# A graph network's row picking: four parts in place of five, and the two halves of the one-hots change engines

### What is the reference?

```python
def _nnconv(x, src, dst, edge_attr, ew, eb, rw, rb):
    W = (edge_attr @ ew + eb).reshape(edge_attr.shape[0], x.shape[1], rw.shape[1])
    xj = x[src]
    msg = jnp.einsum('ei,eio->eo', xj, W)
    agg = jax.ops.segment_sum(msg, dst, num_segments=x.shape[0])
    return agg + x @ rw + rb
...
for i in range(N_LAYERS - 1):
    h = _nnconv(h, src, dst, edge_attr, edge_w[i], edge_b[i], root_w[i], root_b[i])
    h = _batchnorm(h, bn_gamma[i], bn_beta[i])
    h = jax.nn.relu(h)
```

### What was edited?

A row's 100 nodes lie in four parts of 25. So a picked tile takes 8 matmuls of 400 columns in place of 10 of 320, the candidates per edge are 25 in place of 20, and a one-hot has four parts. ScalarE now makes the one-hots of the first three picked tiles, with the absolute differences in a buffer of their own (`fars`), written two chunks ahead; VectorE makes those of the other two, in three buffers, one per slot.

```diff
-PARTS = 5
+PARTS = 4
...
-        hots_b = sb("hots_b", [P, PARTS * PAIR * P], F32R)
+        fars = sb("fars", [P, PARTS * TRIPLE * P])
+        hots_b = [sb(f"hots_b{j}", [P, PARTS * PAIR * P], F32R) for j in range(SLOTS)]
...
@@ ScalarE
                     if not (first and j == 0 and layer == 0):
-                        act.wait_ge(s_pick_b, c)
+                        act.wait_ge(s_hot_a, c)
                     for m in range(PARTS):
-                        last = nc.scalar.activation(hot_b[:, m, :], code_s[j][:, TRIPLE * P:], ACT.Abs,
+                        last = nc.scalar.activation(far[:, m, :], code_s[j][:, 0:TRIPLE * P], ACT.Abs,
                                                     bias=rowpart_neg[0:ROWS, m:m + 1])
                     last.then_inc(s_far, 1)
 
-                def hot_b_step(r, j, layer=layer):
-                    act.wait_ge(s_far, r * SLOTS + j + 1 + layer * CHUNKS)
-                    nc.scalar.activation(hot_b, hot_b, ACT.Relu, scale=-1.0, bias=1.0).then_inc(s_hot_b, 1)
+                def hot_a_step(r, j, first, layer=layer):
+                    c = r * SLOTS + j + layer * CHUNKS
+                    act.wait_ge(s_far, c + 1)
+                    if not (first and j == 0 and layer == 0):
+                        act.wait_ge(s_pick_a, c)
+                    nc.scalar.activation(hot_a, far, ACT.Relu, scale=-1.0, bias=1.0).then_inc(s_hot_a, 1)
...
                 def step(r, j, first, last):
+                    if later := ahead(r, j, last, 2):
+                        far_step(*later, first and j + 2 < SLOTS)
                     if then := ahead(r, j, last, 1):
                         edge_step(*then, first and j + 1 < SLOTS)
-                        hots(*then, first and j + 1 < SLOTS)
+                        dist_step(*then, first and j + 1 < SLOTS)
+                    if later:
+                        hot_a_step(*later, first and j + 2 < SLOTS)
+                    if then:
+                        onehot_step(*then)
...
@@ VectorE
-            def hot_a_step(r, j, first, layer):
+            def hot_b_step(r, j, first, layer):
                 c = r * SLOTS + j + layer * CHUNKS
                 dve.wait_ge(s_codes[j], loads(layer, r))
-                if not (first and j == 0 and layer == 0):
-                    dve.wait_ge(s_pick_a, c)
+                if not (first and layer == 0):
+                    dve.wait_ge(s_pick_b, c - SLOTS + 1)
                 for m in range(PARTS):
-                    last = v.tensor_scalar(hot_a[:, m, :], code_s[j][:, 0:TRIPLE * P], rowpart[0:ROWS, m:m + 1],
+                    last = v.tensor_scalar(hot_b[j][:, m, :], code_s[j][:, TRIPLE * P:], rowpart[0:ROWS, m:m + 1],
                                            None, ALU.is_equal)
-                last.then_inc(s_hot_a, 1)
+                last.then_inc(s_hot_b, 1)
...
                     if later := ahead(r, j, last, 2):
-                        hot_a_step(*later, first and j + 2 < SLOTS, layer)
+                        hot_b_step(*later, first and j + 2 < SLOTS, layer)
```

More of the change, by code:

```diff
@@ L162, in gnn @@
         hots_a = sb("hots_a", [P, PARTS * TRIPLE * P], F32R)
-        hots_b = sb("hots_b", [P, PARTS * PAIR * P], F32R)
+        fars = sb("fars", [P, PARTS * TRIPLE * P])
+        hots_b = [sb(f"hots_b{j}", [P, PARTS * PAIR * P], F32R) for j in range(SLOTS)]
         hot_a = hots_a[0:ROWS, :].rearrange("b (m e) -> b m e", m=PARTS)
-        hot_b = hots_b[0:ROWS, :].rearrange("b (m e) -> b m e", m=PARTS)
+        far = fars[0:ROWS, :].rearrange("b (m e) -> b m e", m=PARTS)
+        hot_b = [hots_b[j][0:ROWS, :].rearrange("b (m e) -> b m e", m=PARTS) for j in range(SLOTS)]
         picked = sb("picked", [P, PICKED * D * PART])
@@ L465, in step @@
                         pool.wait_ge(s_bases, 1)
-                        pool.wait_ge(s_hot_a, 2)
+                        pool.wait_ge(s_hot_b, 2)
                         pool.memset(g_sum[:, EARLY_G:], 0.0).then_inc(s_clear, 1)
@@ L549, in pick_b_step @@
                     for k in range(PAIR):
-                        last = pick_unit(TRIPLE + k, hot_b, k)
+                        last = pick_unit(TRIPLE + k, hot_b[j], k)
                     last.then_inc(s_pick_b, 1)
@@ L745, in _ @@
                     far_step(0, 0, True)
-                    hot_b_step(0, 0)
+                    hot_a_step(0, 0, True)
                     act.wait_ge(s_rows, 1)
@@ L754, in _ @@
                     onehot_step(0, 0)
+                    far_step(0, 1, True)
                 edge_step(0, 0, True)
+                hot_a_step(0, 1, True)
                 rounds(act, step)
@@ L759, in _ @@
                 if layer < LAYERS - 1:
-                    hots(0, 0, True, layer + 1)
+                    far_step(0, 0, True, layer + 1)
+                    hot_a_step(0, 0, True, layer + 1)
+                    dist_step(0, 0, True, layer + 1)
+                    onehot_step(0, 0, layer + 1)
+                    far_step(0, 1, True, layer + 1)
                     act.wait_ge(s_var, layer + 1)
@@ L855, in _ @@
             split_low(all_cols)
-            def hot_a_step(r, j, first, layer):
+            def hot_b_step(r, j, first, layer):
                 c = r * SLOTS + j + layer * CHUNKS
                 dve.wait_ge(s_codes[j], loads(layer, r))
-                if not (first and j == 0 and layer == 0):
-                    dve.wait_ge(s_pick_a, c)
+                if not (first and layer == 0):
+                    dve.wait_ge(s_pick_b, c - SLOTS + 1)
                 for m in range(PARTS):
-                    last = v.tensor_scalar(hot_a[:, m, :], code_s[j][:, 0:TRIPLE * P], rowpart[0:ROWS, m:m + 1],
+                    last = v.tensor_scalar(hot_b[j][:, m, :], code_s[j][:, TRIPLE * P:], rowpart[0:ROWS, m:m + 1],
                                            None, ALU.is_equal)
-                last.then_inc(s_hot_a, 1)
-            hot_a_step(0, 0, True, 0)
+                last.then_inc(s_hot_b, 1)
+            hot_b_step(0, 0, True, 0)
             dve.wait_ge(s_ends_b, 1)
@@ L1019, in _ @@
                 picked_a_step(0, 0, True)
-                hot_a_step(0, 1, True, layer)
+                hot_b_step(0, 1, True, layer)
                 rounds(dve, step)
@@ L1072, in _ @@
                     continue
-                hot_a_step(0, 0, True, layer + 1)
+                hot_b_step(0, 0, True, layer + 1)
                 mask_step(0, 0, True, layer + 1)
```

### Where does the old version spend its time?

The page is one execution under the profiler, slowest core; times in us unless marked ns, Lnnn a source line. Parts: engine busy times, 40 slices in busy tenths (PEclk is TensorE's granted clock), DMA queues, the critical chain, the costliest instruction groups (busy, mean ns, idle before and its releaser), DMA issues.

```text
span 7131.1 us, 197658 instructions
## 1 busy us (share of the span) xinstructions
PE 7049.2 (99%) x61790; PEld 6531.2 (92%) x61790; DVE 6512.7 (91%) x11103; ACT 5356.6 (75%) x16509; POOL 5312.3 (74%) x5527
## 2 busy tenths in 40 slices
PE   7999999999999999999999999999999999999999
PEld 7999999999999799999999999979999999999997
DVE  8999999999999799999999999979999999999997
ACT  6777777777777577777777777757777777777775
POOL 6777777777777677777777777767777777777775
PEclk9999999999999999999999999999999999999999
DMA  2111111111111111111111111111111111111111
GB/s 67 33 32 32 32 33 32 32 32 33 32 32 32 28 32 32 32 32 32 32 33 32 32 32 32 33 27 32 32 32 32 32 32 32 32 32 33 32 32 30
DMA packets 620034, 232.59 MB, mean 33 GB/s; under 512 B 431106, under 2 KB 619055, under 8 KB 619732
## 3 DMA queue, kind: packets, MB, share of 16 engines
q1 hardware_dynamic: 444596, 186.77, 10.0%
q0 software_dynamic: 175392, 45.25, 8.4%
HBM read 225.53 MB, written 5.94 MB: 32 GB/s over the span
## 4 chain that ended last, share of the span: by engine, by line
POOL 28%; PE 27%; issue 17%; DVE 13%; DMA 11%; DVEq 2%; POOLq 0%; ACT 0%; SPq 0%; ACTq 0%
POOL zxs L438 28%; PE ps_p L531 22%; DMA zxs<-h_table,src_s 6%; DVE zxs L949 5%; DMA src_s<-in_src 4%; DVE picked L922 3%; PE ps_g L560 3%; DVE hots_a L863 2%; DVEq L970 2%; DVE zxs L945 1%; PE ps_g L578 1%; DVE x_all L989 1%; PE ps_p L633 0%; PE ps_p L635 0%; PE ps_g L576 0%
## 5 line engine op out<-in xcount | busy, mean ns | idle before, releaser
L438 POOL DMA_INDIRECT zxs<-h_table,src_s x5481 | 5255.6, 959 | 1738.5 <-issue 1602.6
L531 PE MATMUL ps_p<-h_split,hots_a 125*128 125x320 f32 x23490 | 3647.4, 312 | 19.6 <-DVE hots_a L863 9.5
L531 PEld LDWEIGHTS ps_p<-h_split,hots_a 125*128 125x128 f32 x23490 | 3461.4, 188 | 21.0 <-DVE hots_a L863 10.3
L680 ACT ACTIVATE hots_b<-code_s,rowpart_neg 125x256 fp32r<-125x256 f16 x3915 | 1651.9, 498 | 1580.1 <-PE ps_p L531 1562.6
L531 PE MATMUL ps_p<-h_split,hots_b 125*128 125x320 f32 x15660 | 2505.4, 314 | 0.0
L531 PEld LDWEIGHTS ps_p<-h_split,hots_b 125*128 125x128 f32 x15660 | 2299.0, 188 | 175.5 <-issue 175.5
L694 ACT ACTIVATE onehot<-iota,fact_s 128x32 f32<-128x32 f32 x9396 | 2066.2, 306 | 6.1 <-DMA fact_s<-x_all 6.1
L949 DVE TENSOR_TENSOR zxs<-ps_g,zxs 128x1536 f32<-128x1536 f32 x783 | 1376.3, 1758 | 296.7 <-DMA zxs<-h_table,src_s 245.6
L922 DVE TENSOR_TENSOR picked<-ps_p,masks 128x960 f32<-128x960 f32 (+1 forms) x1566 | 1544.2, 986 | 43.2 <-issue 12.7
L863 DVE TENSOR_SCALAR hots_a<-code_s,rowpart 125x384 fp32r<-125x384 f16 x3915 | 1418.6, 427 | 78.5 <-PE ps_p L531 57.6
L686 ACT ACTIVATE hots_b<-hots_b 125x1280 fp32r<-125x1280 f32 x783 | 998.1, 1275 | 24.9
(11 more groups left out here) (118 smaller groups left out, 912.6 us busy)
## 6 DMA issues: line engine op xcount, KB each, us to landing
code_s<-code_table SPq DMA_DIRECT2D x783, 156.2 KB
zxs<-h_table,src_s POOLq DMA_INDIRECT x5481, 2.3
attr_s<-in_edge_attr SPq DMA_DIRECT2D x783, 48.0 KB
src_s<-in_src SPq DMA_DIRECT2D x783, 6.0 KB
fact_s<-facts_table SPq DMA_DIRECT2D x780, 9.0 KB
facts_table<-x_all SPq DMA_DIRECT2D x1, 2349.0 KB, 7.8
g_sum<-in_dst SPq DMA_DIRECT2D x1, 1566.0 KB, 6.8
h_table<-zxs SPq DMA_DIRECT2D x12, 125.0 KB
```

The costliest lines, as they stand in the source:

```text
L438: pool.indirect_dma_start(out=to, out_offset=None, in_=h_table, in_offset=bass.IndirectOffsetOnAxis(ap=rows[:, t:t + 1], axis=0)).then_inc ...
L531: last = mm(ps_p[:, bank, 0:PART * D], hot[:, m, k * P:(k + 1) * P], h_split[:, h, m, :], start=(m == 0 and h == 0), stop=(m == PARTS - 1 ...
L680: last = nc.scalar.activation(hot_b[:, m, :], code_s[j][:, TRIPLE * P:], ACT.Abs, bias=rowpart_neg[0:ROWS, m:m + 1])
```

### How long did it take before?

| | |
|---|---|
| median of 3 runs | 7132.88 us (7131.98 to 7135.2) |
| the profiled execution: time, span | 7132.99 us, 7131.1 us |
| granted TensorE clock | 0.994 |
| TensorE matmul, weight load busy | 7049.2 us (99%), 6531.2 us (92%) |
| VectorE, ScalarE, GpSimd busy | 6512.7 us (91%), 5356.6 us (75%), 5312.3 us (74%) |
| GpSimd's gathers (line 438), 5,481 | 5255.6 us busy, mean 959 ns, 1738.5 us idle before them |
| of that idle time, put down to the summing matmuls | 8.4 us in 17 waits |
| 30 picking matmuls of 320 columns (one chunk's first three tiles) | 4.65 us |
| ScalarE's one-hots (line 680), waiting for picking matmuls | 1562.6 us in 778 waits |

### What was expected?

GpSimd's gathers were taken to bound the kernel: seven make 8.82 us per chunk, 783 chunks 6,908 us of the 7,131 us span. Other engines' changes stayed within their waits, so 7,131 us was predicted, range 7,114 to 7,165 us.

### Faster or slower?

New time over old: 0.9934, so faster.

The kernel became faster: 7085.84 us (4 runs, 7084.3 to 7088.33), against 7132.72 us before on the same chip (4 runs). The ratio is 0.9934, with a 95% interval of 0.9921 to 0.9947, or 46.9 us less.

The account below looks back on a forecast made before the run.

Parts of the forecast that it names:

- The change touches neither the gathers nor their number.: GpSimd's gathers in the loop: seven back to back at 1.26 us each, so the loop stays at 8.82 us per chunk.
- At worst the sum stays, and any fixed part is saved: TensorE's picking matmuls, 40 of 400 columns for 50 of 320: at 0.48 ns a column, time unchanged or less.
- The sum for VectorE: VectorE per chunk: multiplications and reductions add 0.85 us, masks 0.03, comparisons give back about 0.7; net 0.1 to 0.2 us.
- the slack of 0.31 us: VectorE's formation waits for gathers 245.6 us in all, 0.31 us per chunk, claimed as all its slack.
- The forecast way to a slower kernel: VectorE's comparisons give back only 0.5 us, so it outgrows gathers by about 0.06 us per chunk: near 7,180 us; slower: 0.22.
- loses a wait of 2.0 us per chunk for TensorE: ScalarE's one-hots, made two chunks ahead: 0.3 us more work per chunk, but no more 2.0 us wait for TensorE.

### Why was the prediction wrong?

The prediction was no change, 7,131 us with a range of 7,114 to 7,165 us; 7085.84 us was measured, a ratio of 0.9934 (0.9921 to 0.9947).

**The main cause.** The loop had two limits side by side: GpSimd's seven gathers at 8.82 us per chunk, and TensorE's own work at 26.42/3 = 8.81 us. The change lowered both. The gathers fell to 8.757 us per chunk, because VectorE's single comparisons of 16-bit codes went from 384 elements to 256. A gather that starts during comparisons of 384 mostly takes about 1.02 us in place of 0.94; there were 835 such long gathers (985 to 1,200 ns) before and 194 after. TensorE's own work fell to 26.25/3 = 8.75 us, as read in layer 0, and three chunks of layer 1 took 26.28 us.

The runs show it. With TensorE relieved of a fifth of its picking matmuls and nothing else changed, the kernel took as long as before (ratio 1.000, 0.999 to 1.001), so the gathers were the limit. With VectorE's five comparisons then cut from 384 to 256 elements, the ratio fell to 0.991; with four comparisons of 384 in place of five, which keep VectorE busy for less time than five of 256 (1136.1 us against 1230.6), it stayed at 1.001. Of the gathers that started during comparisons, 62 of 790 became long with the narrow ones, 759 of 779 with the wide ones.

**"The change touches neither the gathers nor their number."** This step failed: the forecast kept the gathers at 8.82 us per chunk. The number stayed and the length did not: their mean went from 959 to 948 ns, 61.9 us in all. The gather's length was taken as a constant of GpSimd. The evidence stood in the very rows that the sum rested on, where one gather takes 0.95 us and the other 1.02 us; asking what VectorE did at the start of the longer one would have shown it.

The section "Who interferes with whom" of the page "SBUF — State Buffer" of the Trainium skill says that VectorE's tensor_scalar can enter a mode that takes the SBUF port pair it shares with GpSimd, and that descriptor generation on GpSimd needs that pair. The trace agrees in direction: 97% of the long gathers before started during these tensor_scalar comparisons. It also says that the later one is blocked until the first one's whole instruction is over. No run here shows which mode the comparisons ran in. Here a gather grew by some 0.07 us where one comparison of 384 has a mean of 427 ns, and during comparisons of 256 (mean 381 ns with five of them) it mostly did not grow at all, so for these gathers the measurement decides; against GpSimd's memsets at a layer's end the same five comparisons took 8.92 us in place of 1.76, which is nearer to what the page says.

**"At worst the sum stays, and any fixed part is saved"**, of TensorE's matmuls. Right, but the saving was not priced, and it was needed. Forty matmuls of 400 columns against fifty of 320 per chunk brought three chunks from 26.42 us, TensorE's own pace, to 26.25 us in layer 0 and 26.28 us in layer 1. Over 87 rounds of three chunks in layer 0 and 174 in the other two layers that makes about 39 us, an estimate. With the engines swapped but five parts kept, TensorE stayed at 26.42 us, the limit changed from the gathers to TensorE, and the kernel gained only 15.4 us of 7142.46 (0.22%). The whole change gained 0.66%, so by the ratios the four parts brought the other 0.44%, about 31 us.

**The sum for VectorE.** Right in its terms: 0.84 us added in the multiplications and reductions where 0.85 was reckoned, and 0.59 us given back in the comparisons (1.81 to 1.22 us per chunk) where 0.7 was reckoned; 1.22 us is close to the 1.24 us (four of 0.31) that the prediction took for a slower kernel. The net 0.25 us stayed inside the slack of 0.31 us, and the gathers, faster by some 0.07 us per chunk, took what was left of it: formation's wait for them fell from 245.6 to 5.8 us. The forecast way to a slower kernel, VectorE outgrowing the gathers, did happen when four parts were made without the swap: 7321.24 us, a ratio of 1.025.

**ScalarE "loses a wait of 2.0 us per chunk for TensorE".** It did not: its one-hots still waited for picking matmuls for 1527.2 us in 779 waits, against 1562.6 us in 778. Nor did its work grow by 0.3 us per chunk: it was busy for 5390.9 us against 5356.6, which is 0.04 us per chunk. Neither shows in the time: after, TensorE waited for these one-hots once, for 7.6 us.

**What stays open.** Why a comparison of 256 mostly lets the gathers through where one of 384 does not was not tried; only these two sizes were run. With 256 it still depends on where the gather starts: in the kernel after, 185 of the 257 that started 0.4 to 0.6 us after the first comparison became long, and 1 of the 336 that started later. After the change the three engines run within 0.01 us per chunk of one another (TensorE's own 8.75 in layer 0, the gathers 8.757 in layer 1, VectorE with hardly a wait for either). The chain of waits names TensorE with 97%, but which of them would hold the others back if one were relieved was not tried.

### What carries over to other kernels?

Where GpSimd issues indirect DMAs without a pause, look at the spread of their durations, not at the mean, and ask what VectorE was doing at the start of the long ones: here shorter single instructions on VectorE made the gathers faster although nothing of theirs was touched, and less VectorE time in instructions as long as before did not. And work out each engine's own pace per round before calling one of them the limit: here two lay within 0.02 us per chunk. Relief for TensorE alone gave nothing, the swap of the engines alone gave a third of the gain, and four parts alone gave a loss.

### What was not expected of the hardware?

That a gather's length depends on the size of VectorE's comparisons beside it was not expected: 1.02 us in place of 0.94 with 384 elements, and mostly no difference with 256. It goes the other way too: VectorE's four comparisons of 256 took about 1.15 us in most chunks, but about 1.34 us where a gather started 0.2 to 0.3 us after the first of them (179 chunks). The timeline of all engines after has such a place:

```profile
3502.61 1.33 DVE L876 TENSOR_SCALAR hots_b<-code_s,rowpart 125x256 fp32r<-125x256 f16 x4
...
3502.89 0.94 POOL L441 DMA_INDIRECT zxs<-h_table,src_s  x1 [0.30 <-issue]
```

There it is the comparisons that grew, by 0.19 us, and the gather that kept its 0.94 us. In the kernel after, past each layer's first 20 chunks, the comparisons took over 1.28 us in 78 of 235 chunks in layer 1 and in layer 2, one in three, and in 9 of 235 in layer 0. That this is why three chunks take 26.28 us in layer 1 and 26.25 us in layer 0 was not tested. And at a layer's end, beside GpSimd's memsets, the five comparisons of 384 took 8.92 us, as a row of the kernel before from each of two timelines shows, GpSimd's and VectorE's:

```profile
2379.30 1.78 POOL L491 MEMSET g_sum<- 128x2000 f32 x1 [13.44 <-PE ps_p L635]
```

```profile
2380.05 8.92 DVE L863 TENSOR_SCALAR hots_a<-code_s,rowpart 125x384 fp32r<-125x384 f16 x5 [5.55 <-DMA code_s<-code_table]
```
